# Cross attention with two heads in one PSUM tile, a separate path for the first item, and one residual buffer

**Profile.** The page is one execution under the profiler, slowest core; times in us unless marked ns, Lnnn a source line. Parts: engine busy times, 40 slices in busy tenths (PEclk is TensorE's granted clock), DMA queues, the critical chain, the costliest instruction groups (busy, mean ns, idle before and its releaser), DMA issues.

```text
span 404.6 us, 7627 instructions
## 1 busy us (share of the span) xinstructions
PE 348.0 (86%) x2784; PEld 184.6 (46%) x2800; DVE 261.7 (65%) x669; ACT 270.2 (67%) x379; POOL 167.3 (41%) x255
## 2 busy tenths in 40 slices
PE   4083999989899999988999899979889898998786
PEld 2052455644454544544445545443335456545454
DVE  3165367889999898862889788755228481832340
ACT  6792656586454568687766567678889874787342
POOL 6206003212244376767576456558638450202020
PEclk9996899999999999999999999999999999999899
DMA  6455714024121302103301212103102231000001
GB/s 201 129 172 161 257 45 126 12 77 127 42 78 47 114 3 81 37 10 116 90 29 30 93 41 80 19 6 109 23 11 81 60 115 28 26 6 27 2 8 44
DMA packets 36736, 27.94 MB, mean 69 GB/s; under 512 B 12495, under 2 KB 35727, under 8 KB 36444
## 3 DMA queue, kind: packets, MB, share of 16 engines
q1 hardware_dynamic: 36700, 27.47, 22.7%
HBM read 5.53 MB, written 1.05 MB: 16 GB/s over the span
## 4 chain that ended last, share of the span: by engine, by line
PE 58%; ACT 14%; DVE 12%; issue 5%; DMA 4%; POOL 4%; SPq 3%; DVEq 0%; ACTq 0%; POOLq 0%
PE ps_o L851 14%; PE ps_v L797 9%; PE ps_e L823 7%; DVE negm L682 7%; ACT e L584 4%; PE ps_v L884 4%; ACT rot L549 3%; PE ps_e L829 3%; PE ps_e L830 3%; PE ps_v L803 2%; PE ps_e L876 2%; PE ps_e L832 2%; SPq L415 2%; PE ps_v L865 2%; PE ps_e L759 2%
## 5 line engine op out<-in xcount | busy, mean ns | idle before, releaser
L682 DVE TENSOR_REDUCE negm<-ps_v 128x6 f32<-128x462 f32 (+5 forms) x272 | 153.8, 614 | 61.2 <-PE ps_v L797 45.5
L584 ACT ACTIVATE e<-ps_e 77x1024 f32<-77x1024 f32 (+2 forms) x192 | 147.4, 807 | 65.4 <-PE ps_e L823 34.8
L851 PE MATMUL ps_o<-e,v_st 77*32 77x512 f32 (+4 forms) x768 | 81.4, 498 | 1.9 <-ACT e L584 0.6
L509 POOL TENSOR_SCALAR_AFFINE_SELECT e<-e 128x256 f32<-128x256 f32 x128 | 51.1, 409 | 36.9 <-ACT e L584 35.5
L797 PE MATMUL ps_v<-k_flat,q_flat 96*128 96x512 bf16 (+3 forms) x256 | 59.8, 301 | 2.5 <-DMA k_flat<-k 0.8
L823 PE MATMUL ps_e<-q_flat,k_flat 128*128 128x384 bf16 (+3 forms) x240 | 48.6, 295 | 7.3 <-ACT e L584 2.5
L487 POOL TENSOR_TENSOR rstd<-var,minus_half 128x4 f32<-128x4 f32 x16 | 16.7, 1042 | 78.5 <-DVE var L638 78.2
L354 POOL TENSOR_TENSOR rot<-rot,tab 128x512 f32<-128x512 f32 (+1 forms) x28 | 27.6, 1007 | 48.2 <-ACT rot L549 48.1
L803 PE MATMUL ps_v<-causal,ident 128*128 128x128 bf16 (+2 forms) x176 | 43.0, 244 | 0.0
L797 PEld LDWEIGHTS ps_v<-k_flat,q_flat 96*128 96x128 bf16 x256 | 21.9, 97 | 33.8 <-DVE negm L682 18.8
L797 PEld LDWEIGHTS ps_v<-kc_flat,q_flat 96*128 96x128 bf16 x512 | 29.2, 103 | 16.6 <-issue 5.0
(11 more groups left out here) (105 smaller groups left out, 471.3 us busy)
## 6 DMA issues: line engine op xcount, KB each, us to landing
q_flat<-q SPq DMA_DIRECT2D x108, 128.0 KB
k_flat<-k SPq DMA_DIRECT2D x36, 128.0 KB
kc_flat<-kc SPq DMA_DIRECT2D x72, 19.2 KB
w<-in_weights SPq DMA_DIRECT2D x1, 1088.0 KB, 5.0
h_tr<-in_x_t SPq DMA_DIRECT2D x4, 256.0 KB, 3.1
resb<-in_x SPq DMA_DIRECT2D x4, 256.0 KB, 5.3
tab<-in_rope SPq DMA_DIRECT2D x1, 1024.0 KB, 8.1
out<-res SPq DMA_DIRECT2D x4, 256.0 KB, 2.3
```

The source lines that it names most:

```text
L509: pool.affine_select(out=both, in_=both, pattern=[[0, 2], [1, P]], compare_op=ALU.is_ge, fill=0.0, base=0, channel_multiplier=-1).then_inc ...
L584: act.activation(e[0:keys, place % 2, 2 * u:2 * u + 2, 0:cols], ps_e[0:keys, E_AT[at] % E_RING, :, 0:cols], ACT.Exp).then_inc(e_done, 1)
L682: dve.tensor_reduce(negm[n % RING][:, t, h:h + heads], src[:, 0:heads * keys].rearrange("p (h k) -> p h k", h=heads), AX_X, ALU.max, negat ...
L851: ins = pe.matmul(ps_o[32 * j:32 * j + 32, S - cols:S], v_st[n % RING][0:keys, at_v:at_v + 32], e[0:keys, place % 2, j, 0:cols], start=fir ...
```

**Starting point.**

| | before |
|---|---|
| median of 3 runs | 406.52 us (405.43 to 408.57) |
| the profiled execution | 406.29 us, span 404.6 us, granted clock 0.983 |
| TensorE (PE) busy | 348.0 us, 86% of the span |
| ScalarE (ACT) busy | 270.2 us, 67% |
| VectorE (DVE) busy | 261.7 us, 65% |
| GpSimd (POOL) busy | 167.3 us, 41% |

**Computes.**

```python
def _L0_xattn_ref(q, k, v, mask, ...):
    qh, kh, vh = (_split_heads(...) for ...)          # 16 heads of 8
    scores = jnp.einsum('bhqd,bhkd->bhqk', qh, kh) / scale
    scores = jnp.where(mask == 0, -1000000000.0, scores)
    m = jnp.max(scores, axis=-1, keepdims=True)
    e = jnp.exp(scores - m) * mask.astype(scores.dtype)
    probs = e / (jnp.sum(e, axis=-1, keepdims=True) + 1e-09)
    attn = jnp.einsum('bhqk,bhkd->bhqd', probs, vh)
    ...
    x = attn @ Wo.T + bo + residual                   # then a layer norm

def _forward(x, y, ...):
    h = _ln(x, ln1_g, ln1_b)
    a = _attn(rope(q), rope(k), v, causal=True)       # self attention
    x = x + (a @ sa_wo + sa_bo)
    h = _ln(x, ln2_g, ln2_b)
    a = _attn(rope(q), rope(k_of_y), v_of_y, causal=False)
    x = x + (a @ ca_wo + ca_bo)
    h = _ln(x, ln3_g, ln3_b)
    return x + (jax.nn.gelu(h @ fc1_w + fc1_b) @ fc2_w + fc2_b)
```

**Change tried.** Cross attention: the first 64 keys of two heads are put on the 128 partitions of a PSUM bank (two matmuls of 64 columns each write its halves), and the last 13 keys of eight heads share one bank, 16 partitions a head. An item then has five exponentials of 128x1024 in place of eight of 77x1024, and "pv" has four matmuls of 32 columns and one of 128 for each half of the heads. The mask bias is added by matmuls with the constant tiles `twice` and `spread`. v is prepared in the two layouts `v_main` and `v_rest`, with more and smaller VectorE operations. First item: its k comes before its q, both are split by VectorE, the DMAs of its q stack are issued by two engines, x_t and weights are loaded in smaller pieces, and ScalarE's fills of `q_flat` go to GpSimd. TensorE multiplies zeros 7 times before its first input and 30 times after the first q. The biased residual is kept in `res` itself (`resb` is gone). `TAKES` is a new order of the steps.

```diff
+CROSS_STEPS = [(b, rest) for b in range(2) for rest in range(2)]
+CROSS_EXPS = [(0, 0), (0, 1), None, (1, 0), (1, 1)]
...
+    if n // B != SELF:
+        order_ = [("exp", 0), ("exp", 1), ("exp", 2), ("pv", 0), ("exp", 3), ("pv", 1), ("keep", 0), ("norm", 0), ("exp", 4),
+                  ("pv", 2), ("pv", 3), ("keep", 1), ("norm", 1)]
+        return [(kind, n, k) for kind, k in order_]
...
+    if n == 0:
+        return [("kc0", 0, 0), ("q0", 0, 0), ("kc_parts", 0, 0), ("kc_parts", 0, 1), ("q_parts", 0, 0), ("q_parts", 0, 1),
+                ("masks", 0, 0)]
...
-TURNED_BY_DVE = (0, 2, 4)
+TURNED_BY_DVE = (0, 1, 2, 4)
...
+def slot_at(n, step):
+    slots = (2, len(SELF_STEPS), 2)
+    return sum(slots[i // B] for i in range(n)) + (step if n // B == SELF else step // 2)
+PV_OF_SLOT = {slot_at(n, k): pv_at(n, k) for n in range(ITEMS) for k in range(len(STEPS[n // B]))
+              if n // B == SELF or CROSS_STEPS[k][1] == 0}
+def cross_before(n):
+    return n - 1 if n % B else SELF * B - 1
...
-        resb = several(B, "resb", [P, T, D])
...
+        ctx_rest = several(B, "ctx_rest", [P, P])
...
+        kc_flat = several(Q_RING, "kc_flat", [P, H * KEY_AT], BF16)
...
+        v_main = several(RING, "v_main", [P, H // 2, VW])
+        v_rest = several(RING, "v_rest", [P, H // 2, VW])
+        of_rest = sb("of_rest", [P, H // 4, 2])
+        twice = sb("twice", [P, P], BF16)
+        spread = sb("spread", [P, P], BF16)
...
+        def stack_parts(queue, dst, parts, of_query, split_to, count, done, which=range(PARTS)):
+            for part in which:
+                queue.wait_ge(split_to, (count - 1) * SPLIT + PART_AT[part])
+                for other in range(PARTS):
+                    c = part * PARTS + other if of_query else other * PARTS + part
+                    queue.dma_start(dst[c:STACK:BLOCKS], parts[:, part, :]).then_inc(done, 16)
...
             sp.dma_start(w[:, 0:W_FIRST], weights[:, 0:W_FIRST]).then_inc(first_in, 16)
-            inputs(0)
-            sp.dma_start(vec[:], vectors).then_inc(first_in, 16)
+            sp.dma_start(ctx_tr[0][:], ctx_t[0]).then_inc(ctx_in[0], 16)
+            sp.dma_start(vec[:], vectors).then_inc(vec_in, 16)
             sp.dma_start(mask_i, mask.rearrange("(t p) k -> p t k", p=P)).then_inc(masks_in, 16)
             sp.dma_start(mask_ti, mask_t).then_inc(masks_in, 16)
             inputs(1)
...
+                if kind == "q_parts" and n == 0:
+                    if k:
+                        sp.wait_ge(q_filled, 1)
+                        stack_parts(sp, q_st[0], q16[0], True, q_split, 1, q_stacked[0], FIRST_Q_BY["sp"])
+                        sp.dma_start(w[:, W_FIRST:W_NEXT], weights[:, W_FIRST:W_NEXT]).then_inc(first_in, 16)
+                        sp.dma_start(row[:], rows.partition_broadcast(P)).then_inc(rows_in, 16)
+                        inputs(2)
...
+            fill_q(q_flat[0])
+            for m in (ident16, ident, causal, causal_t, twice, spread):
...
-            def add_row(b, src, r):
-                pool.tensor_tensor(resb[b][:], src[b][:], row[:, r:r + 1, :].broadcast_to([P, T, D]), ALU.add)\
-                    .then_inc(resb_ready[b], 1)
+            def add_row(b, r):
+                pool.tensor_tensor(res[b][:], res[b][:], row[:, r:r + 1, :].broadcast_to([P, T, D]), ALU.add)\
+                    .then_inc(biased[b], 1)
...
+                if kind == "kc0":
+                    pool.wait_ge(ctx_set, B + b)
+                    pool.wait_ge(ctx_in[b], 16)
+                    pool.tensor_copy(ctx_rest[b][:].rearrange("p (g k) -> p g k", k=VAT)[:, :, 0:REST],
+                                     ctx_tr[b][:, MAIN:SK].unsqueeze(1).broadcast_to([P, H // 2, REST])).then_inc(ctx_set, 1)
...
-            act.wait_ge(fill_set, 2)
-            to_fill = [(q, 0) for q in q_flat] + [(k, 1) for k in k_flat]
...
+            act.dma_start(x_tr[0][:], x_t[0]).then_inc(x_t_in[0], 16)
+            act.wait_ge(fill_set, 1)
+            act.activation(fill[:, 1:2], fill[:, 0:1], ACT.Copy)
+            to_fill = list(k_flat)
...
+                elif kind == "exp" and CROSS_EXPS[k]:
+                    bank, u = CROSS_EXPS[k]
+                    slot = slot_at(n, 2 * bank)
+                    if slot >= 2 and u == 0:
+                        act.wait_ge(pv_done, PV_OF_SLOT[slot - 2] + 1)
+                    act.activation(e[:, slot % 2, 2 * u:2 * u + 2, :], ps_e[:, E_AT[at] % E_RING, :, :], ACT.Exp)\
+                        .then_inc(e_done, 1)
+                elif kind == "exp":
+                    if n:
+                        act.wait_ge(pv_done, pv_at(cross_before(n), 3) + 1)
+                    act.activation(e_rest[:], ps_e[:, E_AT[at] % E_RING, :, :], ACT.Exp).then_inc(e_done, 1)
...
+                if kind == "kc0" and n == 0:
+                    for to, done in ((kc16[:, 0, 0:SK], kc_split), (first_kc, v_out)):
+                        dve.tensor_scalar(to, src[:, 0:SK], column(V_BK0), SCALE, ALU.add, ALU.mult).then_inc(done, 1)
+                if kind == "kc_parts" and (n, k) == (0, 0):
+                    dve.wait_ge(v_out, V_AT[PLACE[("kc0", 0, 0)]] + 1)
+                    dve.wait_ge(kc_split, 1)
+                    for to in (first_rest, kc16[:, 1, 0:SK]):
+                        dve.tensor_tensor(to, first_kc, kc16[:, 0, 0:SK], ALU.subtract).then_inc(kc_split, 1)
+                if kind == "kc_parts" and (n, k) == (0, 1):
+                    dve.wait_ge(kc_split, 3)
+                    dve.tensor_tensor(kc16[:, 2, 0:SK], first_rest, kc16[:, 1, 0:SK], ALU.subtract).then_inc(kc_split, 1)
+                if kind == "q_parts" and (n, k) == (0, 0):
+                    dve.wait_ge(e_done, E_AT[PLACE[("q0", 0, 0)]] + 1)
+                    dve.tensor_copy(q16[0][:, 0], val[:]).then_inc(q_split, 1)
+                    dve.wait_ge(q_split, 1)
+                    dve.tensor_tensor(rot[:, 0], val[:], q16[0][:, 0], ALU.subtract).then_inc(q_split, 1)
+                    dve.wait_ge(q_split, 2)
+                    dve.tensor_tensor(q16[0][:, 1], rot[:, 0], started[:, 0:1].broadcast_to([P, S]), ALU.add).then_inc(q_split, 1)
+                if kind == "q_parts" and (n, k) == (0, 1):
+                    dve.wait_ge(q_split, 3)
+                    dve.tensor_tensor(q16[0][:, 2], rot[:, 0], q16[0][:, 1], ALU.subtract).then_inc(q_split, 1)
...
-                        dve.tensor_tensor(v_of[n % RING][0:SK, 0, :, VAT:VAT + HD],
-                                          src[0:SK, 0:D].rearrange("p (h d) -> p h d", h=H),
-                                          row[0:SK, R_V[a], :].rearrange("p (h d) -> p h d", h=H), ALU.add).then_inc(v_out, 1)
+                        main, rest = (src[:, at_:at_ + D].rearrange("p (j i d) -> p j i d", i=2, d=HD) for at_ in (0, D))
+                        to_rest = v_rest[n % RING][:].rearrange("p j (i c) -> p j i c", i=2)[:, :, :, 0:HD]
+                        linked(dve.tensor_tensor(to_rest, rest, own_row, ALU.add))
+                        for i in range(2):
+                            keys = slice(i * MAIN, (i + 1) * MAIN)
+                            dve.tensor_tensor(v_main[n % RING][keys, :, i * VAT:i * VAT + HD], main[keys, :, i, :],
+                                              own_row[keys, :, i, :], ALU.add).then_inc(dve_done, 1)
+                            links[0] += 1
+                        for b_ in range(2):
+                            ins = dve.tensor_tensor(to_rest[:, b_ * GROUP:(b_ + 1) * GROUP], to_rest[:, b_ * GROUP:(b_ + 1) * GROUP],
+                                                    of_rest[:].unsqueeze(3).broadcast_to([P, GROUP, 2, HD]), ALU.mult)
+                            if b_ == 0:
+                                linked(ins)
+                        ins.then_inc(v_out, 1)
...
+            def keep_warm(count):
+                for _ in range(count):
+                    pe.matmul(ps_o[:], m_all[0][:, 0, :], m_all[0][:].rearrange("p t c -> p (t c)"), start=True, stop=True)
+            pe.wait_ge(m_set, 1)
+            keep_warm(WARM_EARLY)
+            pe.wait_ge(first_in, 16)
...
+                    pe.wait_ge(x_t_in[b], 16)
                     pe.matmul(e_unit()[:, 0], w[:, W_Q0], x_tr[b][:], start=True, stop=True).then_inc(e_full, 1)
+                    if n == 0:
+                        keep_warm(WARM_LATE)
...
+                        for i in range(2):
+                            pe.matmul(dst[i * MAIN:(i + 1) * MAIN, 0:D], ctx_tr[b][:, 0:MAIN], w[:, W_V[a]], start=True, stop=True,
+                                      skip_group_check=True)
+                        ins = pe.matmul(dst[:, D:2 * D], ctx_rest[b][:], w[:, W_V[a]], start=True, stop=True,
...
-                        elif a == LAYER0:
-                            dst = pair[0:SK, jj, :]
-                            pe.matmul(dst, kc_st[n % Q_RING][:, h, :], queries[:, h, :], start=True, stop=False)
```

(78 more changed lines are left out.)

185 lines of the change are left out of this document (110 added, 75 removed).

**Outcome.** Change in run time: +0.62%.

The changed kernel takes 408.73 us (median of 20 runs, 405.36 to 413.16) against 405.84 us for the kernel before (20 runs): a ratio of 1.0062, 95% interval 1.0038 to 1.0086. It is 0.6% slower, where 378 us were forecast.

The account below looks back on a forecast made before the run. A start with almost no TensorE work, a middle with TensorE 86% busy and a cross attention tail set the end. Sum: 406.5 - 14 - 2 - 5 - 8 + 1 = 378.5 us; predicted 378 us, range 364 to 392.

Parts of the forecast that it names:

- shorter waits: Waits under the new order of steps, counted within the 8 us forecast from fewer exponentials on ScalarE.
- the start: Before the first score: fills moved, k ahead of q, splits on VectorE, two engines issuing the stack; 14 us gain.
- TensorE's term: Score matmuls of a first-layer item fall from 7.0 to about 5.7 us; 5 us gain over eight items.
- the warm-up: TensorE's mean granted clock is 0.983, so warming it up can give at most 7 us; 2 us counted.
- the row at 37.37 us: Row of the chain of waits before the change, read as the begin of the first score.
- the forecast 20 us: Time at which the first score was expected after the changes to the start, about 20 us in place of 37.37.
- 2 us for both: TensorE's pv part of an item, claimed to stay near 2 us with the change.
- ScalarE: 8 us forecast: Eight exponentials an item become five, 24 us less work over eight items, mostly off the path; 8 us gain counted.
- VectorE: 1 us of cost forecast: Extra v operations, some 1.5 us an item, cost 0 to 2 us; 1 us counted.

**Why the prediction was wrong.**

**The main cause.** The new order of steps loses in the self attention stage what the change wins around it. That stage, from the end of the first layer to the end of the last self item, takes 167.7 us in place of 160.4, though its matmuls are the same. Twice the order sends the next item's k stack (nine transfers of 128 KB) immediately ahead of the small transfer of the row maxima that the exponentials of the second and third self item wait for. In the kernel before, no stack stood ahead of the first of these, and the stack ahead of the second had been issued 1.1 us earlier. The maxima take 4.3 us to arrive in place of 2.7 and 2.8, TensorE stands idle, and its clock falls to half (1.2 GHz) for 3.4 us each time. With the bytes of these k stacks taken out of the changed kernel, and everything else kept, the maxima took 2.70 us, no half clock followed, the stage took 162.2 us, and the kernel 404.86 us in place of 408.73. The forecast had no term for this stage at all, without a reason; it counted the new order only as a help, with shorter waits. No run separated how the 5.5 us divide between the wait and the clock. As an estimate: TensorE's waits for the maxima fell from 4.9 to 2.6 us with the light stacks, and 6.8 us at half clock cost at most 3.4 us, together 5.7. The other 1.8 us of the 7.3 stay open; the spread among the kernels in the old order is 1.6 us. The stage took 167.5 to 170.9 us in the five other profiled kernels with the new order and full stacks, the kernel before in that order among them, and 160.4 to 162.0 us in the kernel before and its two variants in the old order. The changed kernel in the old order took 166.6 us though its maxima were issued as in the kernel before (the second took 3.9 us), so the collision is not the only thing that can lengthen the stage.

**The failed steps by size.** The forecast was a gain of 28 us, and the two profiled executions show 0.4 us. Of the 27.6 us between them, 11.2 lie in the start, 7.3 in the self stage that had no term, 4.7 in TensorE's term (set against the rest of the first layer), 2.4 in those of ScalarE and VectorE (set against the last stage) and 2 in the warm-up. The medians have the change 2.9 us slower than the kernel before, where the profiled executions have it 0.4 us faster; this further part was not isolated.

**The start: 14 us forecast, 2.8 us seen at best.** This is the largest miss. The step that failed is the reading of the row at 37.37 us in the chain of waits before. I took it for the first score; it is the first score of the second item. The first item's scores start at 21.7 us before and at 18.7 us after, a gain of 3 us, so that the first score came near the forecast 20 us says nothing for the 14 us. The second item's scores wait for the last of a long row of DMA issues on SyncE, 0.61 us or more each, and the change moved only six of the first item's q stack to another engine: the first maximum of these scores is done at 36.2 us in place of 39.0. Even that is not sure. Five profiled executions with the changed start and the new order had it at 36.2, 37.6, 40.7, 41.1 and 41.6 us; in the last three SyncE took 5.9 to 6.3 us to issue the four residual loads, against 3.2 and 2.9 us in the first two. In four profiled executions with the start of before it took 2.2 to 2.7 us. Why it varies so was not found. With these loads moved behind the second item's stacks, the maximum was done at 34.9 us, but TensorE then waited 4.3 us for the third item's k stack, and the kernel took 407.0 us, no clear gain. That the late starts make the changed kernel's median (408.73 us) worse than its profiled execution (405.98 us) fits, but wasn't shown.

**The warm-up: 2 us forecast, none seen.** The stretches at half clock add up to 17.1 us after and 13.7 us before: 10.2 us in the first 60 us in both, then two of 3.4 us in the self stage after, and one of 3.4 us near the end before.

**TensorE: 5 us forecast.** The single prices were roughly right: two pairs of 64-column matmuls take 0.55 us, 16 matmuls for the last keys 0.98 us. One was wrong without consequence: four float32 pv matmuls of 32 columns are eight records and take 0.99 us, so an item's pv takes 4 us before (four such steps) and 4.1 us after (two of them and two of 1.06 us), where I had counted 2 us for both. TensorE was busy 3.0 us less between 60 and 143 us (76.4 to 73.4 us), but the first layer from the second item's scores on takes 106.8 us in place of 107.1, so only 0.3 us of the 5 is seen. What took this gain there was not isolated.

**ScalarE: 8 us forecast, 3 us measured.** The mechanism was right and the term too large. With half of each exponential of cross attention left out of the kernel before, ScalarE lost 24.6 us and the kernel 0.7% (402.97 us), all of it or more in the last stage, which went from 95.4 to 90.9 us. The change shows the same there, 90.8 us. Up to 1.7 us of these 4.6 can be the 3.4 us at half clock that the kernel before has in this stage and the other two have not. Elsewhere less of ScalarE's work gave nothing that can be seen.

**VectorE: 1 us of cost forecast, none that can be measured.** Its new work for v is 13.2 us, against 2.2 us before. Without the 16 multiplications that clear other heads from v_rest the changed kernel took 411.07 us, a ratio of 1.0051 (0.9990 to 1.0111) to the kernel before, not to be told from the 1.0062 of the change. My first explanation, that VectorE's pace until 177 us hid the gain, fell: with the maxima of self attention over half of the keys, VectorE lost 36.5 us and the kernel before 0.7%, about 2.7 us, and the changed kernel stayed behind it, by 3.4 us in the medians.

**The sum of what was seen,** in the two profiled executions: 2.8 us at the start, 0.3 us in the rest of the first layer, minus 7.3 us in the self stage, 4.6 us in the last stage, together 0.4 us (the marks are rounded). **The order itself** can't be judged apart from the form: the kernel before in the new order took 420.87 us, the changed kernel in the old order 423.38 us, where v, which that order puts ahead of the first scores, made TensorE wait 12.4 us for a tile that GpSimd fills after its constants. What stays open is whether an order exists that keeps the 4.6 us of the last stage and a self stage of 160 us.

**What to carry to other kernels.**

Before a row of the chain is used as "the first" of anything, look whether the engine did the same work earlier: the chain shows only what ended last. When a change brings a new fixed order of steps, price the stages that it does not mean to touch, and look in the DMA queue for bulk transfers placed just ahead of a small one that an engine waits for. An engine's work can be cut by 25 to 36 us for a gain of 3 us, as here ScalarE's and VectorE's were: its busy time alone is no price.

**What was not expected of the hardware.**

- A small transfer of row maxima took 2.7 us from issue to use with no stack ahead of it, 2.8 us in one kernel and 3.9 us in another when the last of nine transfers of 128 KB had been issued 1.1 us before, and 4.3 us immediately behind them; with VectorE's maxima over half of the keys it took 4.8 and 4.7 us there. Issuing it from another engine's queue didn't help (4.14 and 5.71 us).
- The issue of a DMA on SyncE is not constant: four residual loads of 256 KB took 2.2 to 2.7 us with the old start, and 2.9 to 6.3 us with the new one in the new order (2.1 us where they were moved behind the second item's stacks). Between 10 and 20 us the DMAs move 214 GB/s with the new start and 132 GB/s with the old one, but that does not explain it: two executions with over 6 us moved 202 and 204 GB/s, less than the one with 3.2 us.
